# Attention scores read in pairs of PSUM banks, with the preparation on VectorE spread over more steps

### What is the reference?

```python
# x: 16 sequences x 128 tokens x 256; ctx: 16 x 128 x 64
# 32 query heads and 8 key/value heads of 8 dimensions; 32 experts, 4 per token
def attention(q, k, v):
    scores = jnp.einsum('bkgsd,bktd->bkgst', qh, kh) * scale
    attn = jax.nn.softmax(scores, axis=-1)
    out = jnp.einsum('bkgst,bktd->bkgsd', attn, vh)
    return out.transpose(0, 3, 1, 2, 4).reshape(b, s, E)

x = x + attention(layernorm(x), ctx, ctx)
x = x + moe(layernorm(x))     # softmax router, top 4, silu(x@gate) * (x@up) @ down
```

### What was edited?

One reduction takes the maxima of two banks, and one exponential instruction reads two banks; TensorE issues two score matmuls for maxima, then two for exponentials, and waits for the whole pair to be read before it writes either bank again. The second half of the transposed sums, the rank, the value sums and some copies move by a step. The norm statistics, aggregates and corrections of chunks 1 to 3, and the key splits, get individual places in turns -1 to 8; the last key chunk is joined in two halves. VectorE's and GpSimd's turns are written out without a loop. The fill matmuls at the end of attention go from 15 to 20 and stand in other steps.

```diff
--- before.py
+++ after.py
@@ -58,9 +58,19 @@
 WEIGHT_STEPS = 8
 DOWN_PARTS = 16
 DOWN_HIGH_AT = {(B, 7): range(0, 3), (B + 1, 2): range(3, 4)}
-BUSY_AT = {(B, 3): 3, (B, 4): 2, (B, 6): 2, (B + 1, 0): 3, (B + 1, 4): 2, (B + 1, 6): 3}
+BUSY_AT = {(B, 0): 3, (B, 4): 3, (B, 6): 4, (B + 1, 0): 4, (B + 1, 4): 2, (B + 1, 6): 4}
 TABLE_FIRST = 13
-NORMS_AT = {0: 2, UNROLL - 1: 3}
+NEWTON = ("sq", "corr", "rstd", "shift")
+NORMS_AT = {(-1, 0): [(1, "stats0")], (-1, 1): [(1, "stats1")], (-1, 2): [(1, "stats2")], (-1, 3): [(1, "stats3")],
+            (-1, 4): [(1, f"aggr{n}") for n in range(4)], (-1, 5): [(1, "ve")], (-1, 7): [(1, n) for n in NEWTON],
+            (0, 2): [(2, "stats0")], (0, 3): [(2, "stats1")], (0, 4): [(2, "stats2")], (0, 5): [(2, "stats3")],
+            (1, 2): [(2, f"aggr{n}") for n in range(4)], (1, 3): [(2, "ve")], (1, 7): [(2, n) for n in NEWTON],
+            (2, 4): [(3, "stats0")], (2, 5): [(3, "stats1")], (5, 3): [(3, "stats2")], (6, 3): [(3, "stats3")],
+            (7, 3): [(3, f"aggr{n}") for n in range(4)], (7, 5): [(3, "ve")], (8, 3): [(3, n) for n in NEWTON]}
+SEEDS_AT = {-1: 1, 1: 2, 7: 3}
+KEYS_AT = {(0, 1): ("high", 1, 0, UNROLL), (0, 6): ("join", 1, 0, UNROLL), (1, 0): ("high", 2, 0, UNROLL), (1, 5): ("join", 2, 0, UNROLL),
+           (2, 2): ("high", 3, 0, UNROLL), (3, 3): ("join", 3, 0, UNROLL // 2), (4, 3): ("join", 3, UNROLL // 2, UNROLL)}
+LOW_AT = {0: 1, 1: 2, 2: 3}
 RESULTS_FROM = FIRST_PAGES + RING + TOP_K
 SUMS_FROM = FIRST_PAGES + 2 * RING
 LAG = 4
@@ -529,8 +539,8 @@
                     pe.wait_ge(kdiag_in[b.slot], b.turns(16 * QUAD, 16 * QUAD))
                 if g == 0:
                     pe.wait_ge(qmax_copied, b.times(NQ, q + 1))
-                if live(b.plus(-1)) or u >= 2:
-                    pe.wait_ge(max_taken, b.times(KVH, u - 1))
+                if u % 2 == 0 and (live(b.plus(-1)) or u):
+                    pe.wait_ge(max_taken, b.times(KVH, u))
                 nc.tensor.matmul(max_ps[u % 2], qtmax[:, b.k % 2, q, g, :],
                                  kdiag[:, b.slot, q, :, :].rearrange("p j t -> p (j t)"),
                                  start=True, stop=True).then_inc(max_scores, 1)
@@ -539,8 +549,8 @@
                 q, j = h // QUAD, h % QUAD
                 if j == 0:
                     pe.wait_ge(qexp_copied, b.times(NQ, q + 1))
-                if live(b.plus(-1)) or h >= 2:
-                    pe.wait_ge(exp_taken, b.times(KVH, h - 1))
+                if h % 2 == 0 and (live(b.plus(-1)) or h):
+                    pe.wait_ge(exp_taken, b.times(KVH, h))
                 nc.tensor.matmul(exp_ps[h % 2], kdiag[:, b.slot, q, j, :],
                                  qtexp[:, b.k % 2, q, :, :].rearrange("p g s -> p (g s)"),
                                  start=True, stop=True).then_inc(exp_scores, 1)
@@ -601,20 +611,22 @@
 
             def turn(b):
                 for u in range(KVH):
-                    do(scores_for_max, b.plus(1), u)
-                    do(scores_for_exp, b, u)
+                    if u % 2 == 0:
+                        do(scores_for_max, b.plus(1), u)
+                        do(scores_for_max, b.plus(1), u + 1)
+                        do(scores_for_exp, b, u)
+                        do(scores_for_exp, b, u + 1)
                     if u == 0:
                         do(transpose_sums, b.plus(-1), 0)
                         do(sum_values, b.plus(-1), 1)
+                        do(route_rank, b.plus(-3))
                     if u == 1:
                         do(queries_for_exp, b, 1)
-                        do(route_rank, b.plus(-3))
                     if u == 3:
                         do(queries_for_max, b.plus(2), 0)
+                    if u == 4:
                         do(transpose_sums, b.plus(-1), 1)
-                    if u == 4:
                         do(route_transpose, b.plus(-2))
-                    if u == 5:
                         do(sum_values, b, 0)
                     if u == 6:
                         do(queries_for_exp, b.plus(1), 0)
@@ -623,7 +635,7 @@
                     if b.k == -1:
                         keep_busy(1, pv_ps)
                     if (b.k, u) in BUSY_AT:
-                        if (b.k, u) == (B, 3):
+                        if (b.k, u) == (B, 0):
                             pe.wait_ge(max_taken, KVH * B)
                         keep_busy(BUSY_AT[(b.k, u)], max_ps[0])
 
@@ -723,13 +735,15 @@
                     dve.wait_ge(krows_v.sem, krows_v.at("rows", Idx(0, c - 1)))
                 nc.vector.tensor_copy(khigh[:, :], chunk_keys(c)).then_inc(krows_v.sem, 1)
 
-            def join_parts(c):
-
-                done = 0 if c else NQ * S
-                raw = chunk_keys(c)[:, done:]
+            def join_parts(c, first, last):
+
+                cols = slice(first * NQ * S, last * NQ * S)
+                raw = chunk_keys(c)[:, cols]
                 dve.wait_ge(krows_v.sem, krows_v.at("low", Idx(0, c)))
-                nc.vector.scalar_tensor_tensor(raw.bitcast(F32R), khigh[:, done:].bitcast(F32), cst[:, C_SPLIT:C_SPLIT + 1], raw,
-                                               ALU.mult, ALU.add).then_inc(krows_v.sem, 1)
+                op = nc.vector.scalar_tensor_tensor(raw.bitcast(F32R), khigh[:, cols].bitcast(F32), cst[:, C_SPLIT:C_SPLIT + 1], raw,
+                                                    ALU.mult, ALU.add)
+                if last == UNROLL:
+                    op.then_inc(krows_v.sem, 1)
 
             def first_diagonal():
 
@@ -775,18 +789,11 @@
                     w("rstd")
                     nc.vector.scalar_tensor_tensor(shift1[:, bs], mv1[:, bs, 0], -1.0, rstd1[:, bs], ALU.mult, ALU.mult).then_inc(inc, 1)
 
-            def norm1_piece(c, u):
-
-                norms = (("stats0",), ("stats1",), ("stats2",), ("stats3",), ("aggr0", "aggr1", "aggr2", "aggr3"), ("ve",),
-                         ("sq", "corr"), ("rstd", "shift"))
-                for name in norms[u]:
-                    norm1(c, name)
-
             def take_max(b, u):
                 q, g = u // G, u % G
-                dve.wait_ge(max_scores, b.times(KVH, u + 1))
-                nc.vector.reduce_max(qrow[:, b.slot, q, g, :, 3, 0], max_ps[u % 2].rearrange("p (j t) -> p j t", t=S),
-                                     AX).then_inc(max_taken, 1)
+                dve.wait_ge(max_scores, b.times(KVH, u + 2))
+                nc.vector.reduce_max(qrow[:, b.slot, q, g:g + 2, :, 3, 0], ps[:, 2:4, :].rearrange("p n (j t) -> p n j t", t=S),
+                                     AX).then_inc(max_taken, 2)
 
             def reciprocals(b, q):
                 dve.wait_ge(sums_back, b.times(NQ, q + 1))
@@ -903,15 +910,16 @@
                 for u in range(KVH):
                     if u == 7:
                         do(choose, b2, "top")
-                    do(take_max, b.plus(1), u)
-                    if b.k in NORMS_AT:
-                        norm1_piece(NORMS_AT[b.k], u)
-                    if 0 <= b.k < B // UNROLL - 1 and u == 1:
-                        high_keys(b.k + 1)
-                    if 0 <= b.k < B // UNROLL - 1 and u == 6:
-                        join_parts(b.k + 1)
-                    if b.k == -1 and u >= UNROLL:
-                        norm1(1, norm1_v.names[u - KVH])
+                    if u % 2 == 0:
+                        do(take_max, b.plus(1), u)
+                    for c, name in NORMS_AT.get((b.k, u), ()):
+                        norm1(c, name)
+                    if (b.k, u) in KEYS_AT:
+                        part, c, first, last = KEYS_AT[b.k, u]
+                        if part == "high":
+                            high_keys(c)
+                        else:
+                            join_parts(c, first, last)
                     if u == 0:
                         do(norm2, b2, "sq")
                     if u == 1:
@@ -946,15 +954,14 @@
             for name in norm1_v.names[-4:]:
                 norm1(0, name)
             first_diagonal()
-            join_parts(0)
+            join_parts(0, 1, UNROLL)
             nc.vector.tensor_copy(reached[:, :], cst[:, C_REACHED:C_REACHED + P]).then_inc(zeroed_v, 1)
             nc.vector.memset(every[:, :], 1.0).then_inc(zeroed_v, 1)
             nc.vector.memset(sofar[:, :, :], 0.0).then_inc(zeroed_v, 1)
             nc.vector.tensor_copy(regions[:, :], cst[:, C_START:C_START + E]).then_inc(zeroed_v, 1)
             dve.wait_ge(zeroed_v, 8)
-            for name in norm1_v.names[:-4]:
-                norm1(1, name)
-            attention(dve, turn)
+            for k in range(-3, B + 3):
+                turn(Idx(0, k))
 
 
             def own(name):
@@ -1136,10 +1143,10 @@
                 nc.scalar.copy(qtexp[:, b.k % 2, q, :, :].rearrange("p g s -> p (g s)"), qt_ps[q]).then_inc(qexp_copied, 1)
 
             def exponentials(b, h):
-                act.wait_ge(exp_scores, b.times(KVH, h + 1))
+                act.wait_ge(exp_scores, b.times(KVH, h + 2))
```

(18 more changed lines are left out.)

### What does the profiler show before the change?

How to read it: one execution, slowest core, us unless ns; L and a number is a source line. 1 busy time by engine, 2 the same in 40 slices (tenths; PEclk the granted TensorE clock), 3 DMA queues, 4 the chain that set the end, 5 groups by cost and what they waited for, 6 DMA issues and landing times.

```text
span 357.0 us, 10170 instructions
## 1 busy us (share of the span) xinstructions
PE 318.1 (89%) x2157; PEld 241.2 (68%) x2158; DVE 279.7 (78%) x1104; ACT 259.1 (73%) x705; POOL 213.7 (60%) x270
## 2 busy tenths in 40 slices
PE   0888988999999999999979979999999989989950
PEld 0654555566665666666545779999998978979940
DVE  7899999888888888888565677777657885877774
ACT  1458888798999999998856457777776765767840
POOL 1433323667766666665677137777776674776770
PEclk9999999999999999999995999999999998999995
DMA  7869811222676897611222546556677797677744
GB/s 245 209 174 316 285 31 45 79 91 88 204 204 207 241 315 228 207 50 61 78 77 108 146 137 186 182 183 194 208 223 223 257 283 249 207 234 217 215 130 139
DMA packets 45895, 63.84 MB, mean 179 GB/s; under 512 B 9619, under 2 KB 36382, under 8 KB 45856
## 3 DMA queue, kind: packets, MB, share of 16 engines
q1 hardware_dynamic: 37936, 46.07, 44.8%
q0 software_dynamic: 7632, 17.07, 13.0%
q10 hardware_dynamic: 288, 0.26, 0.2%
HBM read 37.93 MB, written 27.53 MB: 183 GB/s over the span
## 4 chain that ended last, share of the span: by engine, by line
PE 59%; DVE 12%; issue 11%; POOL 7%; DMA 7%; ACT 1%; POOLq 1%; DVEq 0%; SPq 0%; ACTq 0%
PE ps L672 13%; PE ps L534 9%; PE ps L557 7%; PE ps L544 6%; PE ps L666 5%; PE ps L509 4%; POOL slots L1294 4%; DVE qrow L788 4%; DMA results<-probs,dest 3%; PE ps L693 3%; PE ps L566 3%; PE ps L690 3%; PE ps L678 2%; PE ps L691 2%; DMA x<-x_in_dram 2%
## 5 line engine op out<-in xcount | busy, mean ns | idle before, releaser
L1346 POOL DMA_INDIRECT results<-probs,dest x95 | 100.2, 1055 | 49.3 <-issue 25.2
L788 DVE TENSOR_REDUCE qrow<-ps 128x4 fp32r<-128x512 f32 x128 | 86.1, 684 | 9.4 <-PE ps L534 8.6
L1294 POOL DMA_INDIRECT slots<-slotrow,pos x64 | 64.6, 1009 | 40.4 <-issue 23.7
L1142 ACT ACTIVATE probs<-ps 128x512 f32<-128x512 f32 x128 | 75.2, 601 | 7.0 <-PE ps L544 6.3
L672 PE MATMUL ps<-guw,probs 128*128 (+1 forms) x380 | 78.6, 330 | 0.0
L534 PE MATMUL ps<-scoring 128*128 128x512 f32 x128 | 59.7, 466 | 4.7 <-DVE qrow L788 3.6
L672 PEld LDWEIGHTS ps<-guw,probs 128*128 128x128 f32 x380 | 60.1, 192 | 0.2 <-ACT probs L1231 0.2
L544 PE MATMUL ps<-scoring 128*128 128x512 f32 x128 | 51.2, 402 | 0.0
L534 PEld LDWEIGHTS ps<-scoring 128*128 128x128 f32 x128 | 23.9, 187 | 38.5 <-DVE qrow L788 25.8
L1058 DVE TENSOR_TENSOR probs<-probs,ps 128x96 f32<-128x96 f32 x95 | 24.0, 253 | 31.0 <-ACT probs L1215 27.1
L1221 ACT COPY probs<-ps 128x256 f32<-128x256 f32 x95 | 35.3, 372 | 13.4 <-PE ps L693 7.9
(11 more groups left out here) (125 smaller groups left out, 623.1 us busy)
## 6 DMA issues: line engine op xcount, KB each, us to landing
krows<-slots SPq DMA_DIRECT2D x95, 132.0 KB
qrow<-results SPq DMA_DIRECT2D x15, 512.0 KB
guw<-gate_up SPq DMA_DIRECT2D x16, 384.0 KB
slots<-cst SPq DMA_DIRECT2D x4, 1056.0 KB, 10.3
dw<-down SPq DMA_DIRECT2D x8, 384.0 KB
krows<-ctx_k SPq DMA_DIRECT2D x4, 512.0 KB, 4.9
x<-x_in_dram SPq DMA_DIRECT2D x4, 512.0 KB, 5.9
xn<-x_by_group SPq DMA_DIRECT2D x16, 128.0 KB, 2.1
```

What stands on the lines that cost most here:

```text
L788: nc.vector.reduce_max(qrow[:, b.slot, q, g, :, 3, 0], max_ps[u % 2].rearrange("p (j t) -> p j t", t=S), AX).then_inc(max_taken, 1)
L1142: nc.scalar.activation(probs[:, h, :], exp_ps[h % 2], ACT.Exp, scale=SCALE).then_inc(exp_taken, 1)
L1294: nc.gpsimd.indirect_dma_start(slots, bass.IndirectOffsetOnAxis(pos[:, b.slot, k:k + 1], 0), slotrow[:, b.slot, :], None).then_inc(scatter ...
L1346: nc.gpsimd.indirect_dma_start(results, bass.IndirectOffsetOnAxis(dest[:, t.slot:t.slot + 1], 0), yout[:, t.slot, :], None, bounds_check=N ...
```

### How long did it take before?

| | before |
|---|---|
| median of 3 runs | 358.28 us (356.82 to 358.31) |
| the profiled execution | 358.88 us, span 357.0 us |
| PE, DVE, ACT, POOL busy | 318.1, 279.7, 259.1, 213.7 us |
| maxima, L788, DVE | 128 x 684 ns, 86.1 us |
| exponentials, L1142, ACT | 128 x 601 ns, 75.2 us |
| score matmuls, L534 and L544, PE | 128 each, 59.7 and 51.2 us |
| granted clock 90 to 165 us, 185 to 205 us | 1.00, 0.74 |

### What was predicted before the run?

The prediction took a ring of VectorE and TensorE, with ScalarE near full, to bound the kernel. Run-ahead +3, spreading -2 and start -1.5 gave about -0.5 us; a further -1.5 us for uninterrupted early work gave 356.3 us, range 349 to 365.

### What happened to the run time?

Change in run time: +5.2%.

The changed kernel takes 375.35 us (median of 4 runs, 375.32 to 376.42) against 357.66 us before (median of 4 runs, 356.82 to 358.31): it is 17.7 us slower. The ratio of the runs, 1.0517 with a 95% interval of 1.0486 to 1.0548, is not the quotient of the two medians, which is 1.0495; the same holds for the ratios further down. The profiled execution took 376.42 us, its span is 374.4 us.

What follows compares the result with a forecast made beforehand.

Steps and rivals of the forecast that it cites:

- The saving per pair: Merging two maxima or two exponentials: 0.07 us saved per pair, 0.3 us per sequence on VectorE and as much on ScalarE.
- The net loss of run-ahead per sequence: VectorE waits for two matmuls after each pair unless other work covers it: 0.3 us net per sequence, 3 us over ten.
- one ring: From 75.59 to 152.56 us, VectorE and TensorE wait for each other around maxima; sequences take 9.62 us each.
- The early turns: Four sequences from 32.51 to 75.59 us, 10.77 us each; 1.5 us gained there from uninterrupted maxima and exponentials.
- undisturbed maxima: In the heavy early turns, maxima and exponentials are no longer interrupted: 1.5 us gained.
- Moved matmuls count for nothing: Matmuls moved to other places in the order, like unrolled loops and extra fill matmuls, were given no effect on time.
- The start: Second chunk's statistics, at 15.92 us ahead of the first maxima at 17.72 us, leave: 1.5 us gained, 1.8 at most.
- Spreading the preparation: Key splitting and norm pieces on VectorE, 32.51 to 75.59 us, go into gaps: about 0.5 us per sequence, 2 us gained.
- The way to the other side: Strongest slower case: a whole two-matmul wait, 0.9 us, lost in all ten sequences and no early gain: 366 us; slower 0.33.

### Why was the prediction wrong?

The prediction said 356.3 us, a little faster; the kernel takes 375.35 us, 17.7 us slower than before. The main cause is that the pairs take away TensorE's run-ahead: with two banks for maxima and two for exponentials, TensorE may not fill either bank of a pair until both have been read, so VectorE, ScalarE and TensorE wait for each other in turn. With maxima and exponentials back to one bank per instruction, and all else changed, the kernel takes 361.21 us, 14.1 us less. With two single reductions under the waits of a pair it stays at 376.74 us: for the maxima the waiting for both banks costs the time, not the long instruction; for the exponentials the two were not told apart. A second cause is the steps that the change moves: the rank, the second transposes of the sums and the value sums on TensorE, the high part and two copies on ScalarE. With these put back alone the kernel takes 368.76 us, and its loss against the kernel before is 6.5 us smaller. The rest of the change gains 4.6 us: without pairs and with the moved steps back the kernel takes 353.50 us against 358.08 us for the kernel before in the same runs. So the whole is 15.8 us for the pairs, plus 6.5 us for the moved steps, minus 4.6 us; by the ratios of the runs instead of the medians it is 14.5, 7.7 and 3.7 us, so each share is good to about 1 to 2 us.

Step by step:

- **The saving per pair**, forecast as 0.07 us for the maxima: right. A reduction of two banks takes 1222 ns, two single ones in a row 2 x 640 ns before, so 0.06 us. For the exponentials, forecast as much, busy time falls by 0.15 us per pair (75.2 to 65.5 us for 64 pairs).
- **The net loss of run-ahead per sequence**, forecast as 0.3 us over ten sequences: this is the step that failed first. The pairs lengthen a turn by 1.01 us (from 9.50 to 10.51 us) with the moved steps back, and by 0.96 us (from 9.93 to 10.89 us) with the steps moved. The forecast took it that VectorE's other work would cover most of the wait for two matmuls. It doesn't, since that work is bunched: much of it stands behind the last pair of a turn (from 120.45 to 123.07 us in the changed kernel's timeline), while ahead of that pair TensorE has a transpose group, the route transposes and the value sums to do and VectorE has only a reciprocal and a division, 0.25 and 0.29 us. With the moved steps back, VectorE idles 0.5 us more per turn ahead of its maxima with pairs than without (0.93 against 0.41 us). Over turns 5 to 12 its whole idle time grows by 0.73 us per turn and its busy time, in spite of four fewer reductions, by 0.28 us. Going round one ring was not enough either: with the value sums moved behind the last pair of maxima the kernel takes 379.62 us and the turn stays at 10.91 us; in its timeline ScalarE's exponential, its copy of the next queries and the next turn's scores then wait for one another.
- **The early turns.** The forecast confined the loss to ten late sequences and credited 1.5 us for undisturbed maxima in the early ones. The pairs cost 2.1 us in turns 1 to 4 as well (40.3 against 38.2 us, with the moved steps back).
- **Moved matmuls count for nothing**: wrong by 6.5 us in the changed kernel and 8.5 us with single banks. With single banks and the steps moved, the value sums come ahead of the sixth scores for maxima instead of behind them, and VectorE's wait is 0.87 us per turn; with the steps back it is 0.41 us. With pairs the value sums stand between the third and the fourth pair either way, so there the 6.5 us must come from other moved steps, such as the second transposes, which go from ahead of the third pair to behind it. Which step costs how much was not tried apart.
- **The start**, forecast 1.5 us shorter as the norm statistics leave it: the first value sum (TensorE's first matmuls on finished exponentials) comes only 0.4 us earlier with single banks and the steps back (28.37 against 28.77 us). The first reduction does start 1.2 us earlier there (16.53 against 17.72 us), but the statistics, four times 0.42 us, then stand between the maxima of that same turn. In the changed kernel the first value sum comes 3.3 us later. The waits of the pairs cost 2.5 us of it where the moved steps are back and the granted clock stays at 1.00 (30.92 against 28.37 us). The clock is the other part, about 2 us: in the changed kernel TensorE worked in short bursts with waits of up to 0.95 us between them from 16 to 24 us, and its granted clock fell to about a half from 21 to 27 us; two fill matmuls per step in place of one kept it at 1.00 and brought the first value sum forward by 2.0 us. With two single reductions under the waits of a pair, though, TensorE had waits of up to 0.99 us there and kept 1.00, so what made the clock fall stays open.
- **Spreading the preparation**, forecast as 2 us: less than half of what came. Without pairs and with the moved steps back, turns 1 to 4 take 38.2 us against 43.0 us before, 4.8 us less. That the spreading does it is argued: unrolling VectorE's and GpSimd's turns is part of that run and was not tried apart, and neither were the five more fill matmuls at the end of attention.
- **The way to the other side**, a whole wait of 0.9 us in each of ten sequences and 366 us, named the mechanism and nearly its size per turn, but left out the moved steps and the start.

The Trainium skill, "Perfetto Trace Analysis", section "Matmuls", has independent matmul groups rotate through different PSUM banks, so that the evacuation of one overlaps the next group's matmuls. The trace agrees: the change takes two banks as one group, so nothing is left to rotate, and the turn goes from 9.50 to 10.51 us.

### What carries over to other kernels?

Two banks that are filled, read and freed together are one buffer, not two; whether a second pair of banks for each stage would give the run-ahead back was not tried. Weigh the overhead that a merged instruction saves (0.06 us per pair of maxima here, four pairs a turn) against the whole round of wait, refill and wait that stands behind it (1 us per turn here), and follow the round through every engine that TensorE's order ties together: a stage moved off one ring can land on another. When a change has several parts, time its corners: here a part that gains about 4 us was hidden by two that lose about 22 us.

### What did the runs show of the hardware?

One small VectorE operation came to take 1.7 times as long without being changed. The comparison of the chosen experts with the list of experts takes 799 ns on average in the changed kernel (75 to 150 us), 482 ns in the kernel before and 441 ns with maxima and exponentials back to one bank per instruction. The timeline of the changed kernel, VectorE and GpSimd:

```profile
111.30 0.81 DVE L867 TENSOR_TENSOR hot<-topidx,cst 128x128 bf16<-128x128 uint32 x1
```

```profile
111.23 0.72 POOL L1282 TENSOR_TENSOR qrow<-xn,qrow 128x256 fp32r<-128x256 f32 x1
```

And the timeline of the kernel before, at a place where GpSimd has no such subtraction running:

```profile
162.00 0.29 DVE L860 TENSOR_TENSOR hot<-topidx,cst 128x128 bf16<-128x128 uint32 x1
```

In the paired order no reduction stands between VectorE's last norm step and this comparison, and here it meets the whole of GpSimd's subtraction and ends 0.16 us after it. The 0.36 us against single banks are about a third of the turn's loss to the pairs, but it isn't shown that this third would come back if the two were kept apart. With the value sums moved behind the last pair of maxima, and VectorE's list unchanged, the two meet for a shorter time:

```profile
L868 DVE TENSOR_TENSOR hot<-topidx,cst 128x128 bf16<-128x128 uint32 x7 | 3.2, 464 | 1.0
```

The comparison is back at 464 ns, and the turn still takes 10.91 us. The Trainium skill, "SBUF — State Buffer", section "SBUF: two separate sides", describes a port pair that VectorE, in an operation with two SBUF inputs, and GpSimd, in one that reads SBUF, hold in turn, one fully blocking the other. The trace agrees: 0.29 us alone, 0.81 us beside the subtraction.
